# Recommender tower on one core: tables scanned from tile 2 on, and a new order of loads and layers for tiles 0 to 3

**Profile.** The page is one execution under the profiler, slowest core; times in us unless marked ns, Lnnn a source line. Parts: engine busy times, 40 slices in busy tenths (PEclk is TensorE's granted clock), DMA queues, the critical chain, the costliest instruction groups (busy, mean ns, idle before and its releaser), DMA issues.

```text
span 185.2 us, 2478 instructions
## 1 busy us (share of the span) xinstructions
PE 139.8 (75%) x890; PEld 103.7 (56%) x890; DVE 121.4 (66%) x219; ACT 57.4 (31%) x120; POOL 116.9 (63%) x118
## 2 busy tenths in 40 slices
PE   0834115995044896944999999799999999999795
PEld 0411003764013583732867787486778768779684
DVE  4699995741048898078896698788769978714000
ACT  3999402013001212221223323232332241242342
POOL 0677787877788778777787787788778776000000
PEclk9999999999855699799799999999999999999999
DMA  5999999999999997999329999630240111000000
GB/s 183 344 380 387 373 387 349 337 382 372 312 366 387 351 342 241 317 387 351 81 78 320 380 374 338 217 71 20 61 84 19 23 32 25 7 0 0 0 4 0
DMA packets 20240, 40.19 MB, mean 217 GB/s; under 512 B 5060, under 2 KB 8292, under 8 KB 20228
## 3 DMA queue, kind: packets, MB, share of 16 engines
q1 hardware_dynamic: 16256, 36.16, 56.0%
q0 software_dynamic: 3648, 3.74, 7.8%
q10 hardware_dynamic: 324, 0.13, 0.3%
HBM read 39.84 MB, written 0.18 MB: 216 GB/s over the span
## 4 chain that ended last, share of the span: by engine, by line
POOL 43%; PE 33%; issue 14%; DMA 6%; ACT 2%; DVE 1%; ACTq 0%; DVEq 0%
POOL gathered L458 43%; PE ps_h1b L885 6%; PE ps_h1a L885 6%; PE ps_h L911 4%; DMA gathered<-in_tbl,index 4%; PE ps_s L911 4%; PE ps_h1a L1027 2%; DMA index<-in_ids_rows 2%; PE ps_look L842 2%; PE ps_left L873 1%; PE ps_look L827 1%; PE ps_h L1036 1%; PE ps_s L1036 1%; PE ps_look L1027 1%; PE ps_h L881 1%
## 5 line engine op out<-in xcount | busy, mean ns | idle before, releaser
L458 POOL DMA_INDIRECT gathered<-in_tbl,index x114 | 116.7, 1024 | 39.5 <-issue 34.4
L673 DVE TENSOR_REDUCE scan_parts<-rows 128x11 f32<-128x704 f32 x36 | 29.4, 876 | 0.0
L885 PE MATMUL ps_h1b<-z,W_sb 128*128 128x256 f32 x104 | 27.1, 406 | 0.0
L885 PE MATMUL ps_h1a<-z,W_sb 128*128 128x256 f32 x104 | 24.8, 391 | 1.6 <-issue 1.5
L827 PE MATMUL ps_look<-onehot,sum_parts 128*32 128x256 bf16 x192 | 9.7, 309 | 20.5 <-DVE sum_parts L591 11.0
L885 PEld LDWEIGHTS ps_h1a<-z,W_sb 128*128 128x128 f32 x104 | 20.1, 195 | 5.0 <-issue 2.3
L885 PEld LDWEIGHTS ps_h1b<-z,W_sb 128*128 128x128 f32 x104 | 21.0, 207 | 3.0
L614 DVE SCALAR_TENSOR_TENSOR picked<-row_all,ids_sb,ps_look 128x512 bf16<-128x512 uint8 x24 | 17.2, 742 | 6.9 <-PE ps_look L827 6.9
L596 DVE TENSOR_SCALAR onehot<-block_all,ids_sb 128x6144 bf16<-128x6144 bf16 x7 | 13.3, 1905 | 8.7 <-DMA block_all<-blocks_dram 8.7
L827 PEld LDWEIGHTS ps_look<-onehot,sum_parts 128*32 128x32 bf16 x192 | 3.8, 100 | 26.2 <-issue 10.2
L735 DVE TENSOR_REDUCE sum_parts<-rows 128x8 f32<-128x512 f32 (+1 forms) x23 | 16.0, 742 | 2.0 <-DMA rows<-in_small_tables 1.9
(11 more groups left out here) (110 smaller groups left out, 167.7 us busy)
## 6 DMA issues: line engine op xcount, KB each, us to landing
rows<-in_scan_tables SPq DMA_DIRECT2D x36, 352.0 KB, 9.8
block_all<-blocks_dram SPq DMA_DIRECT2D x14, 768.0 KB, 14.0
rows<-in_small_tables SPq DMA_DIRECT2D x11, 320.0 KB, 6.6
rows<-in_small_tables SPq DMA_DIRECT2D x12, 256.0 KB, 7.1
gathered<-in_tbl,index POOLq DMA_INDIRECT x114, 2.3
row_all<-row_dram SPq DMA_DIRECT2D x28, 48.0 KB, 8.3
W_sb<-in_W SPq DMA_DIRECT2D x4, 256.0 KB, 11.1
W_sb<-in_W SPq DMA_DIRECT2D x1, 512.0 KB, 11.3
```

Source lines behind the costliest of these rows:

```text
L458: pool.indirect_dma_start(gathered[:, b, n, :], None, tables[GATHERED[f]], bass.IndirectOffsetOnAxis(index[:, t * TILE_CHUNKS + c, f:f + 1 ...
L673: dve.tensor_reduce(scan_parts[:, s, first:first + PIECE_ROWS], scan_rows[s % 2][:, k * PIECE_ROWS * DIM:(k + 1) * PIECE_ROWS * DIM].rearr ...
L885: last = pe.matmul(ps_first(t, n), W1_sb[:, k, n * P:(n + 1) * P], z[:, t % 2, k, :], start=(k == 0), stop=(k == KT - 1))
```

**Starting point.**

| | before |
|---|---|
| time, median of 3 (us) | 187.79 (186.47 to 188.13) |
| profiled execution: time, span (us) | 187.03, 185.2 |
| busy: TensorE, VectorE, GpSimd, ScalarE (us) | 139.8, 121.4, 116.9, 57.4 |
| indirect gathers | 114 |
| bytes moved (MB), mean GB/s | 40.19, 217 |
| chain that ended last: GpSimd, TensorE, issue, DMA | 43%, 33%, 14%, 6% |

**Reference program.**

```python
e = jnp.stack([tbl_0[ids[:, 0]], ..., tbl_31[ids[:, 31]]], axis=1)   # 2048 x 32 x 64
s = jnp.sum(e, axis=-1)
z = s[:, ROW] * s[:, COL]                                            # all pairs of fields
h = jnp.concatenate([z, dense_ctx], axis=1)
h = jnp.maximum(h @ W_top1 + b_top1, 0.0)
h = jnp.maximum(h @ W_top2 + b_top2, 0.0)
return h @ W_top3
```

**Modification.** Two tables are scanned from tile 2, the third from 3 and the fourth from 6 (before: 2, 3, 5, 7). With nine gathered fields and two chunks a tile, the gathers of tiles 0 to 7 go from 18, 18, 16, 14, 14, 12, 12, 10 to 18, 18, 14, 12, 12, 12, 10, 10. The loads of the id blocks of tile 2 and of W2 go ahead of the first scanned table. For tiles 1 to 3 TensorE does the second layer of the tile before and the first half of the tile's own first layer ahead of `sums_of_others`; ScalarE and VectorE follow that order, and the 36 sums of pieces are dealt out anew. The load of the gathers' indices is issued first on ScalarE's queue.

```diff
-FIRST_TILE = [2, 3, 5, 7]
+FIRST_TILE = [2, 2, 3, 6]
+EARLY = 3
-PLAN = {0: (0, 4, 5), 1: (0, 4, 5), 2: (0, 0, 3), 3: (3, 0, 3), 4: (0, 0, 3), 5: (3, 0, 3)}
+EARLY_PLAN = [(3, 6, 2, 1), (0, 6, 2, 1), (0, 6, 0, 0)]
+PLAN = {3: (0, 0, 4), 4: (2, 0, 3)}
...
-            if t == 0:
+            if t <= EARLY:
                 return (ps_h1[0][:, 0:TB], ps_h1[1][:, 0:TB], ps_h2[:, 0:TB], ps_s[:, TB:2 * TB])[n]
...
-            sp.wait_ge(tables_split, 2)
-            load_scanned(0)
+            load_blocks(2)
+            sp.dma_start(W2_sb[:, :, :], W2.rearrange("(k p) n -> p k n", p=P)).then_inc(weights_in, 16)
+            sp.wait_ge(row_picked, LOOK_NUMBER[0, False, LOOKS - 1] + 1)
+            load_rows(2)
+            load_dense(1)
             sp.wait_ge(keys_found, 2)
...
-            load_dense(1)
-            sp.dma_start(W2_sb[:, :, :], W2.rearrange("(k p) n -> p k n", p=P)).then_inc(weights_in, 16)
-            load_blocks(2)
-            sp.wait_ge(row_picked, LOOK_NUMBER[0, False, LOOKS - 1] + 1)
-            load_rows(2)
+            sp.wait_ge(tables_split, LOOKS)
+            load_scanned(0)
+            load_scanned(1)
             sp.wait_ge(keys_stored, 32)
             load_keys(2)
-            sp.wait_ge(tables_split, LOOKS)
-            load_scanned(1)
             sp.wait_ge(onehot_built, 1)
             load_blocks(3)
...
+            act.dma_start(index[:, :, :], ids_rows).then_inc(index_in, 16)
             act.dma_start(first_number[:, :], ids_first).then_inc(first_in, 16)
-            act.dma_start(index[:, :, :], ids_rows).then_inc(index_in, 16)
...
+            for t in range(EARLY):          # VectorE
+                weigh_at, gather_at, split_at, end_at = EARLY_PLAN[t]
                 build_onehot(t + 2)
+                pick_rows(t + 2, 0)
+                pick_rows(t + 2, 1)
+                multiply_pairs(t + 1, 0)
+                pick_rows(t + 2, 2)
+                sum_pieces(weigh_at)
+                weigh_units(t)
+                sum_pieces(gather_at)
                 if SCANS[t + 1]:
                     build_scan_onehot(t + 1)
                 pick_scan_rows(t + 1)
                 sum_gathered(t + 1, 0)
                 split_gathered(t + 1)
+                sum_pieces(split_at)
+                multiply_pairs(t + 1, 1)
+                sum_pieces(end_at)
...
+            def early_step(t):              # TensorE
+                pe.wait_ge(h1_ready, (t + 1) * KT)
+                sums_of_small(t + 1)
+                pe.wait_ge(onehot_built, t + 2)
+                look_up(t + 2, 0)
+                look_up(t + 2, 1)
+                pair_factors(t + 1, 0)
+                if t == 0:
+                    pe.wait_ge(weights_in, 32)
+                second_layer_part(t, 0)
+                look_up(t + 2, 2)
+                second_layer_part(t, 1)
+                wait_first_half(t + 1)
+                first_layer_part(t + 1, 0, (0, 1))
+                first_layer_part(t + 1, 1, (0, 1))
+                third_layer(t)
+                look_up_scanned(t + 1)
+                pe.wait_ge(y_copied, t + 1)
+                first_layer_part(t + 1, 2, (0, 1))
+                sums_of_others(t + 1)
+                pair_factors(t + 1, 1)
+                first_layer_part(t + 1, 3, (0, 1))
+                pe.wait_ge(z_ready, t * 3 + 6)
+                first_layer_part(t + 1, 0, (2, 3))
+                first_layer_part(t + 1, 1, (2, 3)).then_inc(h1_in_psum, 1)
+                first_layer_part(t + 1, 2, (2, 3))
+                first_layer_part(t + 1, 3, (2, 3)).then_inc(h1_in_psum, 1)
...
-            pe.wait_ge(h1_ready, KT)
-            second_layer(0)
-            for t in range(1, TILES - 2):
+            for t in range(EARLY):
+                early_step(t)
+            second_layer(EARLY)
+            for t in range(EARLY + 1, TILES - 2):
                 first_layer(t)
                 second_layer(t)
```

More of the change, by code:

```diff
@@ L102 @@
 LOOK_ORDER = [(t, False, i) for t in range(2) for i in range(LOOKS)]
[L103 to L107, removed]
+for step in range(TILES - 1):
+    scan_looks = [(step + 1, True, j) for j in range(scan_banks(step + 1))]
+    small_looks = [(step + 2, False, i) for i in range(LOOKS if step + 2 < TILES else 0)]
+    LOOK_ORDER += small_looks + scan_looks if step < EARLY else scan_looks + small_looks
 LOOK_NUMBER = {look: n for n, look in enumerate(LOOK_ORDER)}
@@ L313, in columns @@
             return slice(sum(ROWS[:g]) * DIM, sum(ROWS[:g + 1]) * DIM)
-        def picks_of(t):
-            look = (t, True, scan_banks(t) - 1) if scan_banks(t) else (t, False, LOOKS - 1)
-            return LOOK_NUMBER[look] + 1
         halves = [slice(c * P, (c + 1) * P) for c in range(TILE_CHUNKS)]
@@ L422, in _ @@
                     load_rows(t + 3)
+                if t + 2 < TILES:
+                    sp.wait_ge(h1_in_psum, t * 2 + 2)
+                    load_dense(t + 2)
                 if t + 4 < TILES:
@@ L425, in _ @@
                     load_blocks(t + 4)
[L426 to L431, removed]
                 if t + 3 < TILES:
@@ L435, in _ @@
                     load_keys(t + 3)
+                if t < NS - 2:
+                    sp.wait_ge(scan_summed, (t + 1) * PIECES)
+                    load_scanned(t + 2)
                 if 1 <= t < LAST:
@@ L519, in _ @@
             act.wait_ge(bias_in, 32)
-            for t in range(TILES - 2):
+            for t in range(EARLY):
                 first_units(t, 0)
-                if t >= 1:
+                first_units(t, 1)
+                copy_sums(2 * t + 3, small_sums)
+                copy_right(t + 1, 0)
+                second_units(t, 0)
+                second_units(t, 1)
+                copy_results(t, t + 1)
+                copy_sums(2 * t + 4, other_sums)
+                copy_right(t + 1, 1)
+            for t in range(EARLY, TILES - 2):
+                first_units(t, 0)
+                if t > EARLY:
                     copy_results(t - 1, t)
@@ L684, in _, with sum_pieces @@
             summed = [0]
-            def sum_pieces(t, place):
-                for _ in range(PLAN[t][place] if t in PLAN else 0):
+            def sum_pieces(count):
+                for _ in range(count):
                     s, k = divmod(summed[0], PIECES)
@@ L766, in _ @@
             pick_rows(1, 2)
-            for t in range(TILES - 2):
+            for t in range(EARLY):
+                weigh_at, gather_at, split_at, end_at = EARLY_PLAN[t]
                 build_onehot(t + 2)
-                if t >= 1:
-                    weigh_units(t - 1)
+                pick_rows(t + 2, 0)
[5 more added lines that the diff above has]
+                sum_pieces(gather_at)
                 if SCANS[t + 1]:
                     build_scan_onehot(t + 1)
-                sum_pieces(t, 0)
                 pick_scan_rows(t + 1)
@@ L777, in _ @@
                 split_gathered(t + 1)
-                sum_pieces(t, 1)
+                sum_pieces(split_at)
+                multiply_pairs(t + 1, 1)
+                sum_pieces(end_at)
+            for t in range(EARLY, TILES - 2):
+                onehot_at, split_at, end_at = PLAN[t] if t in PLAN else (0, 0, 0)
+                build_onehot(t + 2)
+                if t > EARLY:
+                    weigh_units(t - 1)
+                build_scan_onehot(t + 1)
+                sum_pieces(onehot_at)
+                pick_scan_rows(t + 1)
+                sum_gathered(t + 1, 0)
+                split_gathered(t + 1)
+                sum_pieces(split_at)
                 pick_rows(t + 2, 0)
@@ L783, in _ @@
                 multiply_pairs(t + 1, 1)
-                sum_pieces(t, 2)
+                sum_pieces(end_at)
             t, b = LAST, 1
@@ L896, in first_layer @@
                     if n == KT - 1:
-                        if t >= 1:
-                            third_layer(t - 1)
+                        third_layer(t - 1)
                         look_up_scanned(t + 1)
@@ L913, in second_layer_part @@
                 last.then_inc(h2_in_psum, 1)
+            def early_step(t):
[25 more added lines that the diff above has]
+                first_layer_part(t + 1, 3, (2, 3)).then_inc(h1_in_psum, 1)
             def second_layer(t):
+                if t == EARLY:
+                    pe.wait_ge(h1_ready, (t + 1) * KT)
+                    look_up_scanned(t + 1)
                 sums_of_small(t + 1)
@@ L921, in second_layer @@
                 sums_of_others(t + 1)
-                if t == 0:
-                    pe.wait_ge(weights_in, 32)
                 second_layer_part(t, 0)
```

**Forecast.** GpSimd's row of gathers was taken to bound the kernel up to about 116 us, then TensorE. 187.8 - 7.5 (gathers) - 2.5 (landing and start) - 1 (clock) gave 176.8 us, range 171.0 to 183.5.

**Outcome.** The kernel now needs 4.0% more time.

| | before | after |
|---|---|---|
| time, median of 4 runs each (us) | 187.96 (186.47 to 189.54) | 195.25 (194.49 to 196.17) |
| ratio after / before | | 1.0403, 95% interval 1.0355 to 1.0452 |
| profiled execution: time, span (us) | 187.03, 185.2 | 196.17, 194.4 |
| busy: TensorE, VectorE, GpSimd, ScalarE (us) | 139.8, 121.4, 116.9, 57.4 | 143.6, 122.8, 110.3, 57.7 |
| chain that ended last | GpSimd 43%, TensorE 33% | TensorE 44%, SyncE's issues 22%, VectorE 15%, DMA 10% |

The account below looks back on a forecast made before the run.

Parts of the forecast that it names:

- has room for twelve pieces in the first early step: VectorE, busy 5.69 us in the 45 to 60 us window, was to fit twelve sums of pieces into the first early step.
- a hand-over near 106 us: GpSimd's gathers were to stop setting the time near 106 us instead of 116.4, with TensorE ready by then.
- Six gathers fewer ahead of the hand-over: In tiles 2 to 4, 6 of the 8 removed gathers, at 1.25 us each, were to save 7.5 us.
- a faster landing and start: Landing some 2 us shorter as bulk loads end sooner, indices about half a microsecond sooner; 2.5 us for both, an estimate.
- TensorE uses its idle time: Blocks of tile 2 and earlier second layers were to fill TensorE's 16 us idle in 45-60 and 75-90 us, avoiding backlog.
- A clock gain of 1 us: A higher granted clock in the early tiles was to take 1 us off the time.
- The 67 us behind the hand-over stay: From tile 3's second layer at 118.29 us to the span's end at 185.2, TensorE bounds; these 67 us stay unchanged.
- The strongest way to the other side: Late second table or tile 3 blocks stall VectorE; hand-over at 119 us, time about 190; slower by over 1%: 0.07.

**Why the prediction was wrong.**

The forecast was 176.8 us, faster; the kernel became slower, 195.25 us. **The main cause: scanning two tables from tile 2 and a third from tile 3 makes their sums of pieces due early, and the change puts six of these sums, 4.8 us, on VectorE's queue in front of the scanned look-up of tile 2, and six more in front of tile 3's.** The look-up, the sum of that tile's gathered rows and TensorE's work on them all stand behind. With these sums, and six of the first step, made nearly free (2 of 64 values added), the changed kernel took 182.48 us, 12.8 us less; with the twelve of tiles 2 and 3 moved on VectorE's queue, to places where it had waited, it took 184.77 us, 10.5 us less, with all work done. So it is their place, not the work.

Step by step (the hand-over is where GpSimd's gathers stop setting the time and TensorE starts to, at the second layer of tile 3):

- *VectorE, 5.69 us busy in 45 to 60 us, has room for twelve pieces in the first early step, and TensorE is ready at a hand-over near 106 us.* This is the step that failed. It counted VectorE's idle time over a window of the first step, and has no term for the twelve sums of the next two steps, where six each stood between a wait and the work that TensorE waited for. TensorE's waits there were 5.4 and 5.6 us, and the second layer of tile 3 started at 126.06 us, before at 118.29. In the first step there was nearly room: its six sums moved the sum of tile 1's gathered rows by 1.1 us (57.18 us, with light sums 56.04). The Trainium skill's page "PSUM — Partial Sum Buffer" says, in the section "Engine vs sequencer instructions", that the queues of ScalarE, VectorE and GpSimdE are strictly first in, first out; the trace agrees: VectorE spent 4.85 us on sums while the sum of rows whose last gather had started 20 us before stood behind them.
- *Six gathers fewer ahead of the hand-over give 7.5 us, and a faster landing and start 2.5 us, together 10.* In the changed kernel they gave nothing: GpSimd stood 13.9 us for buffers that VectorE had not emptied. Once the sums are out of the way the total holds, with some luck in its parts. In the run with the old order of layers and light sums, 179.14 us, the second layer of tile 3 began at 108.92 us, 9.4 us earlier than before. The first gather started 1.75 us earlier (forecast: half a microsecond); from it to the last gather of tile 4 was 5.4 us less (forecast: 7.5), for the most part because five gathers on the way took over 2 us, before four, and three took 1.1 to 1.2 us instead of 0.94; and the landing took 5.10 us and not 7.20.
- *With second layers in front of the gathers, TensorE uses its idle time and reaches the hand-over without a backlog.* Wrong too, by less. In 45 to 60 us it was busy 8.78 us instead of 4.20, as meant, but the new order binds the three engines more closely. With light sums in both, the new order took 182.48 us and the old one 179.14; with full sums, 195.25 and 189.86. So the order cost 3.3 to 5.4 us beside the new tables. In the run with light sums, one tile took 20.5 us from gathered sum to gathered sum in the new order, in the old order 16.7. Beside the old tables, with all sums behind the gathers, the new order and the new loads together gained 1% at most. There the gathers hid the longer chain: tile 3's rows were summed 22.6 us behind tile 2's (77.33 and 99.94 us), but the chain of waits is a row of gathers up to the last of tile 4, which started at 109.64 us, before at 109.15.
- *A clock gain of 1 us.* It did not come: the mean granted clock was 0.939, before 0.945. It is a mean over the two levels, 1.2 and 2.4 GHz. In 45 to 60 us it rose from 0.65 to 0.85, as forecast, and in 75 to 90 us it fell from 0.84 to 0.74.
- *The 67 us behind the hand-over stay.* Nearly: 68.3 us in the changed kernel and in the variant that took 179.14 us, against 66.9. The eight gathers became look-ups, and TensorE ran 906 matmuls in place of 890. But behind the hand-over its busy time grew by only 0.55 us (63.70 and 63.15 us); the other 0.9 us is idle time whose cause stays open. These 1.4 us were left out of the sum.
- *The strongest way to the other side: the second scanned table or the id blocks of tile 3 come late, VectorE stands behind them, the hand-over comes at 119 us and the time is about 190 us.* It named VectorE's order as the danger, which was right, and the wrong thing to stand in it. VectorE never waited for a scanned table in the changed kernel. The blocks were late, at 68.3 us, but with them loaded 4 us or more earlier the kernel took 193.84 us, only 1.4 us less.

The account in measured medians (beside them the kernel before had 187.15 to 188.13 us): before 187.96; new tables and loads with light sums 179.14; with the sums at full weight 189.86; with the new order of layers 195.25.

What stays open: how much of the 3.3 us of the order lies in which hand-over between TensorE, ScalarE and VectorE, and whether the sums, well placed, would bring the old order near 179 us as well; that was not tried. Nor was the earlier load of tile 3's blocks together with light or moved sums: with light sums in the new order they still stand in the chain of waits, up to 66.95 us.

**What to carry to other kernels.**

When a change makes work due earlier, price it where it stands in its engine's queue, between which wait and which waiter, and not by the engine's idle time in a window: 12 sums of 0.8 us decided between 195.25 and 184.77 us without a change in their number. A saving on the engine that leads the chain of waits is worth its full size only until the next chain comes up; add up that chain, one tile from hand-over to hand-over, before the saving is booked. And a reordering that gives one engine early work can tie it more closely to the others: test it by itself, and beside the change that it is meant to help, since a bound that the change removes can hide what the order costs.

**What was not expected of the hardware.**

The waits named "issue" are not all the engine's own: 5.6 us of TensorE's wait for the scanned look-up of tile 3 bore that name while VectorE's timeline showed the sums and masks that it waited for.

And a wait of TensorE may be paid twice. In the changed kernel TensorE waited 2.4 us for the mask of tile 3, and the next second layer's first eight matmuls took 3.41 us, at a granted clock of 0.50. With the blocks of tile 3 loaded earlier this wait was gone, and the eight took 1.73 us at a clock of 1.00, although the wait of 4.9 us at 55 to 60 us was still there; with the twelve sums moved the wait was 1.8 us and they took 2.53. So the lower clock went with the wait just before; no run changed that wait alone.
